# Gated recurrent audio block on one Trainium2 core: gated state in two groups, input differences moved beside the residual adds, the low part of the transposed norm ahead of the scans, first norm started for three tiles at once

## Chip, core and metric

One core of one Trainium2 chip runs the whole program. The metric is the device time of one execution in microseconds. Three runs of the kernel before took 630.98 to 632.09 us, median 631.71 us.

## What is computed

The input is 16 sequences of 375 frames with 256 features. The reference, cut to what matters:

```python
# tok: three shifted copies of the input, one product
x = concat([input[:, o:o + 369] for o in (0, 3, 6)], -1)
h = einsum('btd,od->bto', x, W) + b
# attn (gated recurrence) on layernorm(h)
gate, u = split(einsum('ntc,hc->nth', ln(h), Wi), 2)      # 384 each
u = depthwise_conv4(u) + conv_b
forget, inp = split(einsum('nth,gh->ntg', u, Wg) + bg, 2)
alpha = exp(-8 * softplus(forget_base) * sigmoid(forget))
xt = sqrt(1 - alpha**2 + 1e-6) * sigmoid(inp) * u
s[t] = alpha[t] * s[t-1] + xt[t]
h = h + einsum('nth,ch->ntc', gelu(gate) * s, Wo)
# ffn with binarized weights (mean(abs(w)) * sign(w)), hidden size 1024
h = h + gelu(ln(h) @ bw1.T + b1) @ bw2.T + b2
```

## The kernel before

Everything of one sequence stays on the chip. The 369 output frames are held as three tiles of 123 frames (frame rows on the partitions) where a norm or a residual is taken, and as 128 channels by 369 frames where the recurrence works; PE transposes between the two. Products that need more than one pass are split: ScalarE (ACT) writes a high part, VectorE (DVE) or POOL the low part (value minus high part), and PE multiplies high by high, high by low and low by high.

The work is a software pipeline written out by hand. Each engine has its own program, a loop over i from 0 to 15 (`body(i, p)`), and semaphores tie them. The order within an engine is the order of the code. In a steady step i (2 to 14) the engines work on these sequences:

- PE: `C_forget(i)`; `A(i+1)`, the tok product from five linear combinations of the shifted input; the transposes of the second norm of i-1; `C_input(i)`; E, the first ffn product of i-1, in two halves with the transposes of the first norm of i+1 between them; `B(i+1)`, which makes u and gate from `xa`; `D(i, i-1)`, the attention product from the gated state `y`; F, the second ffn product of i-1.
- ACT: tanh, exp and ln for decay and beta of i (with two loads of function tables), gelu of the ffn, `xa_parts` (high part of the transposed norm), `last_tap`, `y_part(i)` (L659, high part of the gated state), `ffn_hi` (L646), gelu of the gates, `terms_high(i+2)` (L526), `u_parts(i+1)`.
- DVE: outputs of tok for i+1 (`tok_outputs`) with the moments of the first norm (`moments`, `norm`), `input_term(i)` (L954), `scale_input` (L967), `recur` (three scans, L974) with `xa_low(i+1)` (L914) between the first and the second, `gated` (L980), `x_combine(i+2)` (L852 to L857), `y_low` (L985), `ffn_low` (L995) of two parts with the convolution (L929) between and behind them, `u_low` (L949), then `add_att(i)` (residual, L1002, with `bn_stats`, L1006, and the moments of the second norm, L890 to L900), `norm`, `scale_ffn(i-1)` (L1013).
- POOL (GpSimd): the powers that give 1/sqrt (`rsqrt`, L405), `x_differences(i+2)` (L382 to L386, five subtractions of shifted inputs into `v`), `terms_low(i+2)` (L391), `residual(i)` (L420) and `finish(i-1)` (L446).
- SP: the load of the input of i+3 and the store of the output of i-1, in that order.

`x_differences` waits for `xt_ready`, which DVE's `scale_input` raises. `x_combine` waits for all five differences, and `terms_high` (ACT) and `terms_low` (POOL) follow it; `A` of the next step reads their result. `D` waits for `y_lo`, `B` for `xa_lo`, `C_forget` for `u_lo` and E for `xb_lo` (the low part of the transposed second norm, `xb_low`, L960). Steps 0 and 1, which have other work in them, and step 15, which works chunk by chunk, have orders of their own. L1185 is the line of all split products, so that matmuls are told apart by the names of their tiles; L985's output is named `u_l`, since the gated state of one step lies in the place of u.

Of the kernel before, what the change touches and what calls it, by code (L numbers as in the profile page):

```python
# [33 lines left out]
NSEQ = 16  # L34
# [88 lines left out]
def tower(nc, xT, wtokT, wiT, wgT, woT, w1T, w2T, params, rows, out):  # L123
    with ExitStack() as ctx:
# [147 lines left out]

        def gated_parts(n):

            return (y0_h, y0_l) if at(n, 0) else (flat_uh, flat_ul)
# [5 lines left out]
        def state_by_tile():  # L281

            return state[:, :, :].rearrange("p a b -> p (a b)").rearrange("p (m s r) -> p s m r", s=NT, r=NR)

        def y_by_tile(y):

            return y.rearrange("p (s m r) -> p s m r", s=NT, r=NR)
# [70 lines left out]
        def _(pool):  # L358
# [17 lines left out]
            def x_differences(n, p):  # L376
# [3 lines left out]
                pool.wait_ge(xt_ready, n - 1)  # L380
# [3 lines left out]
                pool.tensor_tensor(v[:, 0], delays(x, 2), delays(x, 0), ALU.subtract).then_inc(x_diff, 1)  # L384
                pool.tensor_tensor(v[:, 3], delays(x, 2), delays(x, 1), ALU.subtract).then_inc(x_diff, 1)  # L385
# [22 lines left out]
            def residual(n, p):  # L408
# [16 lines left out]
            def body(i, p):  # L425
# [65 lines left out]
        def _(act):  # L491
# [80 lines left out]
            def gate_gelu(n, p, chunks=GATE_ORDER):  # L572
                act.wait_ge(gi_done, 6 * n + 2 * KH)
                need(act, y_ready, n - 1)
# [11 lines left out]
            def gates_tanh(n, ms=range(2 * KH)):  # L586

                for m in ms:
# [3 lines left out]
                    if m == KH:  # L592
                        need(act, y_lo, n)
# [55 lines left out]
            def y_part_chunk(n, c):  # L649

                act.wait_ge(y_ready, n + 1 + c)
# [102 lines left out]
        def _(dve):  # L754
# [222 lines left out]
            def gated(n, p):  # L977
                dve.wait_ge(scanned, 3 * n + 3)
                dve.wait_ge(gate_ready, 3 * n + 3)
                dve.tensor_tensor(state[:, :, :], state[:, :, :], gate[:, p], ALU.mult).then_inc(y_ready, 1)  # L980

            def y_low(n):
# [581 lines left out]
```

## Time and profile before

| | |
|---|---|
| median of 3 runs | 631.71 us |
| profiled execution, its time | 631.12 us |
| span of its trace | 629.3 us |
| PE busy | 586.5 us (93%) |
| weight loads (PEld) busy | 572.9 us (91%) |
| DVE busy | 537.3 us (85%) |
| ACT busy | 440.8 us (70%) |
| POOL busy | 244.9 us (39%) |
| mean granted TensorE clock | 0.986 |

The span runs from the first to the last instruction. Shares are averages over the whole span; a wait matters where it ends last. The names of tiles in the rows stand as output, an arrow, and inputs; a row with x3 merges three instructions in a row. POOL's spans are rough, and the ends of matmuls are modelled.

### The profile page before, as it was taken

How to read it: one execution, taken by the hardware profiler on the slowest of the kernel's cores; microseconds unless marked ns; L12 is line 12 of the kernel's file. 1: busy time of each engine (PE TensorE's matmuls, PEld its weight loads, DVE VectorE, ACT ScalarE, POOL GpSimd, SP SyncE). 2: the span in 40 equal slices, each digit the busy share in tenths (PEclk: the TensorE clock that was granted, in tenths of full speed). 3: DMA queues.
4: the chain of work that ended last, by engine and by line, in shares of the span. 5: the costliest groups of instructions: out<-in, count | busy, mean ns of one | idle time of the engine just before them, and what ended most of it. 6: DMA issues, size and time to landing. Idle time of an engine off the chain costs nothing.

```text
span 629.3 us, 10539 instructions
## 1 busy us (share of the span) xinstructions
PE 586.5 (93%) x3976; PEld 572.9 (91%) x3976; DVE 537.3 (85%) x1184; ACT 440.8 (70%) x646; POOL 244.9 (39%) x213
## 2 busy tenths in 40 slices
PE   8999699899999999999999999999999999999885
PEld 8899599899899998989899898989989898999885
DVE  5875879998998989898898989889998988988774
ACT  5687776767858595875859587685858678584852
POOL 4413422543354254345435334444523544410240
PEclk9998989899999999999999999999999999999998
DMA  8300000101001010100001010100101000000001
GB/s 322 128 1 26 0 1 1 49 1 38 13 3 47 1 50 2 43 8 19 30 2 50 1 48 2 29 23 1 50 0 49 2 13 14 1 25 1 26 1 48
DMA packets 5918, 18.38 MB, mean 29 GB/s; under 512 B 582, under 2 KB 951, under 8 KB 5484
## 3 DMA queue, kind: packets, MB, share of 16 engines
q1 hardware_dynamic: 5580, 17.43, 8.4%
q8 instruction: 31, 0.51, 0.3%
q10 hardware_dynamic: 288, 0.28, 0.3%
q14 instruction: 19, 0.16, 0.1%
HBM read 11.67 MB, written 6.05 MB: 28 GB/s over the span
## 4 chain that ended last, share of the span: by engine, by line
PE 33%; DVE 18%; issue 17%; ACT 16%; POOL 14%; DMA 1%; POOLq 0%; SPq 0%; DVEq 0%; ACTq 0%
PE ps L1185 33%; ACT decay L611 4%; POOL v L386 3%; DVE state L967 3%; ACT state L595 3%; DVE state L954 3%; POOL v L382 2%; POOL v L384 2%; DVE u_l L985 2%; POOL v L385 2%; ACT beta L626 2%; ACT L725 2%; ACT xb_h L604 1%; POOL v L383 1%; DVE v L852 1%
## 5 line engine op out<-in xcount | busy, mean ns | idle before, releaser
L1185 PE MATMUL ps<-u_h,wg_h 128*128 128x370 f32 x288 | 98.0, 340 | 1.1 <-DVE u_l L949 1.1
L405 POOL TENSOR_TENSOR rstd<-var_eps,mhalf 123x3 f32<-123x3 f32 (+2 forms) x46 | 35.9, 781 | 158.4 <-DVE var_eps L900 158.4
L1185 PE MATMUL ps<-u_l,wg_h 128*128 128x370 f32 x288 | 96.2, 334 | 0.0
L1185 PE MATMUL ps<-u_h,wg_l 128*128 128x370 f32 x288 | 95.9, 333 | 0.0
L1185 PE MATMUL ps<-xb_h,w_sign 128*128 128x370 f32 x256 | 87.8, 343 | 2.3 <-DVE xb_l L960 2.2
L1185 PE MATMUL ps<-w_sign,g_l 128*123 128x256 f32 x384 | 89.3, 281 | 0.0
L1185 PE MATMUL ps<-w_sign,g_h 128*123 128x256 f32 x384 | 89.1, 281 | 0.0
L1185 PE MATMUL ps<-xb_l,w_sign 128*128 128x370 f32 x256 | 86.1, 336 | 0.0
L391 POOL TENSOR_TENSOR v_l<-v,v_h 128x1230 fp32r<-128x1230 f32 x13 | 45.0, 3463 | 95.9 <-ACT v_h L526 95.9
L929 DVE SCALAR_TENSOR_TENSOR uc<-ps,par,uc 128x368 f32<-128x368 f32 (+2 forms) x144 | 77.0, 593 | 2.0 <-ACT uc L568 1.6
L637 ACT ACTIVATE g<-ps,par,alpha 128x369 f32<-128x369 f32 x128 | 75.3, 696 | 2.3 <-PE ps L1185 2.1
L1185 PEld LDWEIGHTS ps<-w_sign,g_l 128*123 128x123 f32 x384 | 69.2, 184 | 0.0
L1185 PEld LDWEIGHTS ps<-w_sign,g_h 128*123 128x123 f32 x384 | 69.1, 184 | 0.0
L1185 PE MATMUL ps<-xa_h,wi_h 128*128 128x370 f32 x192 | 65.0, 339 | 2.5 <-DVE xa_l L914 1.5
L1185 PE MATMUL ps<-xa_l,wi_h 128*128 128x370 f32 x192 | 63.8, 332 | 0.0
L595 ACT ACTIVATE decay<-ps,half_bg 128x369 f32<-128x369 f32 x48 | 26.7, 572 | 52.8 <-PE ps L1185 52.8
L1185 PE MATMUL ps<-xa_h,wi_l 128*128 128x370 f32 x192 | 63.7, 332 | 0.0
L995 DVE TENSOR_TENSOR g_l<-g,g_h 128x738 fp32r<-128x738 f32 (+1 forms) x36 | 54.7, 1523 | 6.1 <-ACT g_h L646 5.9
L584 ACT ACTIVATE u_h<-uc 128x369 fp32r<-128x369 f32 x48 | 23.3, 514 | 48.2 <-DVE uc L929 48.0
L1185 PEld LDWEIGHTS ps<-u_h,wg_h 128*128 128x128 f32 x288 | 54.8, 190 | 1.6 <-issue 1.0
L1185 PE MATMUL ps<-wo_h,u_h 128*123 128x256 f32 x135 | 39.3, 291 | 17.8 <-DVE u_l L985 15.6
L1185 PEld LDWEIGHTS ps<-u_l,wg_h 128*128 128x128 f32 x288 | 54.9, 191 | 0.0
(174 smaller groups left out, 1695.7 us busy)
## 6 DMA issues: line engine op xcount, KB each, us to landing
x_raw<-xT SPq DMA_DIRECT2D x16, 375.0 KB, 8.9
out<-sums SPq DMA_DIRECT2D x15, 369.0 KB
g<-wgT SPq DMA_DIRECT2D x1, 1152.0 KB, 10.7
sums<-w1T SPq DMA_DIRECT2D x1, 1024.0 KB, 6.2
g<-w2T SPq DMA_DIRECT2D x1, 1024.0 KB, 4.9
sums<-wtokT SPq DMA_DIRECT2D x2, 384.0 KB, 6.4
uc<-wiT SPq DMA_DIRECT2D x1, 768.0 KB, 8.5
beta<-woT SPq DMA_DIRECT2D x1, 384.0 KB, 7.8
```

What stands on the lines that cost most here:

```text
L386: pool.tensor_tensor(v[:, 4], delays(x, 3), delays(x, 2), ALU.subtract).then_inc(x_diff, 1)
L391: pool.tensor_tensor(v_l[:, :, :, :].rearrange("p j k t -> p (j k t)"), v[:, :, :, :].rearrange("p j k t -> p (j k t)"), raw(v_h[:, :, :, ...
L405: pool.tensor_tensor(rstd[which][0:TT, tiles], var_eps[which][0:TT, tiles], mhalf[0:TT, tiles], ALU.pow).then_inc(rstd_ready[which], 1)
L584: act.activation(u_h[:, c, 0:T], uc[:, n % 2, c], ACT.Copy).then_inc(u_hi, 1)
L595: act.activation(dst, ps[:, fg_banks(n)[m], 0:T], ACT.Tanh, scale=0.5, bias=half_bg[:, m:m + 1]).then_inc(tanh_ready, 1)
L611: act.activation(decay[:, n % 2, c], decay[:, n % 2, c], ACT.Exp, scale=decay_c[:, c:c + 1], bias=decay_c[:, c:c + 1]).then_inc(decay_read ...
L637: act.activation(g[:, c], ps[:, e_banks(n)[c], 0:T], ACT.Gelu, scale=alpha1[:, c:c + 1], bias=par[:, S_B1 + c:S_B1 + c + 1]).then_inc(g_re ...
L929: dve.scalar_tensor_tensor(out=uc[:, n % 2, c, d:T], in0=ps[:, BANK_U[c], 0:T - d], scalar=par[:, w:w + 1], in1=uc[:, n % 2, c, d:T], op0= ...
L954: dve.scalar_tensor_tensor(out=state[:, :, :], in0=state[:, :, :], scalar=1.0, in1=uc[:, n % 2], op0=ALU.add, op1=ALU.mult).then_inc(v_rea ...
L967: ins = dve.tensor_tensor(state[:, a:b], state[:, a:b], beta[:, a:b], ALU.mult)
L995: dve.tensor_tensor(g_l[:, a:b], g[:, a:b], raw(g_h[:, a:b]), ALU.subtract).then_inc(g_lo, 1)
L1185: ins = pe.matmul(acc, a, b, start=(first and k == 0), stop=(last and k == len(pairs) - 1))
```

## The change

- **Differences.** `x_differences` is cut in two. Its first three subtractions for sequence i+3 stand on POOL behind `terms_low(i+2)` and wait for `h2_ready`, the first tile of `add_att(i)`; the last two (`x_differences_late`) stand in `residual(i)`, behind the power and the wait for the second norm, ahead of the residual adds. The wait for `xt_ready` is gone. All five so run one step earlier. Step 1 makes the differences of 3 as a whole, and then begins those of 4.
- **xa.** In steps 2 to 14 `xa_low(i+1)` stands ahead of all three scans.
- **Gated state.** From sequence 2 on `gated`, `y_part` and `y_low` work on chunks 0 and 1 (738 columns) and then on chunk 2 (369). The first gating stands behind the second scan, the second behind the third. `x_combine` moves behind `y_low`. `D` waits for the first group at its first product and for the second at its third chunk. `y_before(n)` counts the groups.
- **First norm.** From step 2 on the moments of the three tiles are taken at once, behind `tok_outputs(i+1, 1)`, with one power and one norm, behind `xb_low`.

The diff, cut to its core:

```diff
@@ counting
+        def y_before(n):
+            return n if n <= 2 else 2 * n - 2
+        def y_groups(n):
+            return ((0, KH),) if n < 2 else ((0, 2), (2, KH))
@@ norm_step
-            return n + 1 if n < 2 else 2 * n - 1 + (tiles.stop == NT)
+            return n + 1 if n < 2 else n + 1 + (tiles.stop == NT) if n == 2 else n + 2
@@ POOL: x_differences, residual, body
-                pool.wait_ge(xt_ready, n - 1)
+                if n > DIRECT:
+                    pool.wait_ge(h2_ready, 3 * (n - 3) + 1)
                 x = x_raw[:, p]
                 pool.tensor_tensor(v[:, 1], delays(x, 3), delays(x, 1), ALU.subtract).then_inc(x_diff, 1)
                 pool.tensor_tensor(v[:, 2], delays(x, 4), delays(x, 2), ALU.subtract).then_inc(x_diff, 1)
                 pool.tensor_tensor(v[:, 0], delays(x, 2), delays(x, 0), ALU.subtract).then_inc(x_diff, 1)
+
+            def x_differences_late(n, p):
+                x = x_raw[:, p]
                 pool.tensor_tensor(v[:, 3], delays(x, 2), delays(x, 1), ALU.subtract).then_inc(x_diff, 1)
                 pool.tensor_tensor(v[:, 4], delays(x, 3), delays(x, 2), ALU.subtract).then_inc(x_diff, 1)
...
                     pool.wait_ge(xn2_ready, 3 * n + NT)
+                    if n + 3 < NSEQ:
+                        x_differences_late(n + 3, 1 - p)
...
-                if exists(i + 1) and not at(i, 0):
-                    rsqrt(i + 1, 0, slice(0, 2))
-                    rsqrt(i + 1, 0, slice(2, NT))
+                if at(i, 1):
+                    rsqrt(2, 0, slice(0, 2))
+                    rsqrt(2, 0, slice(2, NT))
+                elif exists(i + 1) and not at(i, 0):
+                    rsqrt(i + 1, 0)
...
+                if at(i, 1):
+                    x_differences(3, 1)
+                    x_differences_late(3, 1)
                 if not at(i, 0) and exists(i + 2):
-                    x_differences(i + 2, p)
                     terms_low(i + 2)
+                if not at(i, 0) and exists(i + 3):
+                    x_differences(i + 3, 1 - p)
@@ ACT: y_part
-                act.wait_ge(y_ready, n + 1)
-                need(act, att_done, 3 * n)
-                act.activation(y_by_tile(gated_parts(n)[0]), state_by_tile(), ACT.Copy).then_inc(y_hi, 1)
+                for k, (a, b) in enumerate(y_groups(n)):
+                    act.wait_ge(y_ready, y_before(n) + k + 1)
+                    if k == 0:
+                        need(act, att_done, 3 * n)
+                    act.activation(y_by_tile(gated_parts(n)[0], a, b), state_by_tile(a, b), ACT.Copy).then_inc(y_hi, 1)
@@ DVE: gated, y_low, body
+                dve.wait_ge(scanned, 3 * n + b)
+                dve.tensor_tensor(state[:, a:b], state[:, a:b], gate[:, p, a:b], ALU.mult).then_inc(y_ready, 1)
...
                     tok_outputs(i + 1, 0)
-                    moments(i + 1, 0, slice(0, 2))
                     tok_outputs(i + 1, 1)
+                    moments(i + 1, 0)
                     xb_low(i - 1)
-                moments(i + 1, 0, slice(2, NT))
-                norm(i + 1, 1 - p, 0, xn, xn1_ready, t1_done, slice(0, 2))
-                norm(i + 1, 1 - p, 0, xn, xn1_ready, t1_done, slice(2, NT))
+                    norm(i + 1, 1 - p, 0, xn, xn1_ready, t1_done)
...
-                recur(i, range(0, 1))
-                xa_low(i + 1, BANK_T1)
-                recur(i, range(1, KH))
-                gated(i, p)
-                if exists(i + 2):
-                    x_combine(i + 2, p)
-                y_low(i)
+                else:
+                    xa_low(i + 1, BANK_T1)
+                    recur(i, range(0, 2))
+                    gated(i, p, 0)
+                    recur(i, range(2, KH))
+                    gated(i, p, 1)
+                    y_low(i, 0)
+                    y_low(i, 1)
+                    if exists(i + 2):
+                        x_combine(i + 2, p)
@@ PE: D
-                        if t == 0 and (k == 0 or at(n, NSEQ - 1)):
-                            pe.wait_ge(y_lo, n + 1 + k)
+                        if t == 0 and at(n, NSEQ - 1):
+                            pe.wait_ge(y_lo, y_before(n) + 1 + k)
+                        elif t == 0 and k in [a for a, b in y_groups(n)]:
+                            pe.wait_ge(y_lo, y_before(n) + 1 + (k > 0))
```

How the order on DVE changes, from the scalings of a steady step to the first `ffn_low` (L967 and L991 are `scale_input`, L914 and L938 `xa_low`, L980 and L1006 `gated`, L985 and L1012 `y_low`, L852 to L857 and L876 to L881 `x_combine`, L995 and L1023 `ffn_low`). Before:

```order
L967 TENSOR_TENSOR state<-state,beta 128x369
L974 SCALAR_TENSOR_TENSOR state<-decay,state 128x369
L914 TENSOR_TENSOR xa_l<-ps,xa_h 128x369 x2
L974 SCALAR_TENSOR_TENSOR state<-decay,state 128x369 x2
L980 TENSOR_TENSOR state<-state,gate 128x1107
L852 SCALAR_TENSOR_TENSOR v<-v 128x2x246
L854 SCALAR_TENSOR_TENSOR v<-v 128x246
L857 SCALAR_TENSOR_TENSOR v<-x_raw,v 128x246
L985 TENSOR_TENSOR u_l<-state,u_h 128x1107
L995 TENSOR_TENSOR g_l<-g,g_h 128x2214
```

and of the change, the same place:

```order
L991 TENSOR_TENSOR state<-state,beta 128x369
L938 TENSOR_TENSOR xa_l<-ps,xa_h 128x369 x2
L998 SCALAR_TENSOR_TENSOR state<-decay,state 128x369 x2
L1006 TENSOR_TENSOR state<-state,gate 128x738
L998 SCALAR_TENSOR_TENSOR state<-decay,state 128x369
L1006 TENSOR_TENSOR state<-state,gate 128x369
L1012 TENSOR_TENSOR u_l<-state,u_h 128x3x246
L1012 TENSOR_TENSOR u_l<-state,u_h 128x3x123
L876 SCALAR_TENSOR_TENSOR v<-v 128x2x246
L878 SCALAR_TENSOR_TENSOR v<-v 128x246
L881 SCALAR_TENSOR_TENSOR v<-x_raw,v 128x246
L1023 TENSOR_TENSOR g_l<-g,g_h 128x2214
```

`xa_low` now stands ahead of the scans, and `x_combine` behind both subtractions of `y_low`.

POOL's order, from the power of the second norm on, over one steady step (L405 and L419 are the powers, L391 and L405 in the second list `terms_low`, L382 to L386 and L392 to L400 the differences, L420 and L436 the residual adds, L446 and L468 `finish`). Before:

```order
L405 TENSOR_TENSOR rstd<-var_eps,mhalf 123x3
L420 TENSOR_TENSOR sums<-h,row 123x256 x3
L446 TENSOR_TENSOR sums<-sums 123x768
L405 TENSOR_TENSOR rstd<-var_eps,mhalf 123x2
L405 TENSOR_TENSOR rstd<-var_eps,mhalf 123x1
L382 TENSOR_TENSOR v<-x_raw 128x246
L383 TENSOR_TENSOR v<-x_raw 128x246
L384 TENSOR_TENSOR v<-x_raw 128x246
L385 TENSOR_TENSOR v<-x_raw 128x246
L386 TENSOR_TENSOR v<-x_raw 128x246
L391 TENSOR_TENSOR v_l<-v,v_h 128x1230
```

and of the change:

```order
L419 TENSOR_TENSOR rstd<-var_eps,mhalf 123x3
L399 TENSOR_TENSOR v<-x_raw 128x246
L400 TENSOR_TENSOR v<-x_raw 128x246
L436 TENSOR_TENSOR sums<-h,row 123x256 x3
L468 TENSOR_TENSOR sums<-sums 123x768
L419 TENSOR_TENSOR rstd<-var_eps,mhalf 123x3
L405 TENSOR_TENSOR v_l<-v,v_h 128x1230
L392 TENSOR_TENSOR v<-x_raw 128x246
L393 TENSOR_TENSOR v<-x_raw 128x246
L394 TENSOR_TENSOR v<-x_raw 128x246
```

The differences now stand on both sides of the power of the second norm, and one power of the first norm is gone.

## Rows read from the trace of the kernel before

**Rows 1.** Waits, whole run: engine, line, releaser: us in total, times, longest.

```profile
PE ps L1185 <- DVE u_l L985: 15.6, 12, 1.4
...
PEld ps L1185 <- DVE xa_l L914: 5.4, 12, 0.5
```

**Rows 2.** Chain that ended last, in order of time, one step: start, us, what.

```profile
346.67 1.67 POOL v L386
```

**Rows 3.** Timeline of PE, same step: start, us, line, instruction, idle before, its releaser.

```profile
337.13 0.33 PE L1185 MATMUL ps<-xb_h,w_sign 128*128 128x370 f32 x1
...
343.49 0.44 PE L1185 MATMUL ps<-xa_h,wi_h 128*128 128x370 f32 x1
...
351.18 0.36 PE L1185 MATMUL ps<-wo_h,u_h 128*123 128x256 f32 x1 [1.34 <-DVE u_l L985]
...
360.14 0.34 PE L1185 MATMUL ps<-u_h,wg_h 128*128 128x370 f32 x1
360.31 0.33 PE L1185 MATMUL ps<-u_h,wg_l 128*128 128x370 f32 x1
```

**Rows 4.** Timeline of DVE, same step and the start of the next.

```profile
335.52 0.97 DVE L960 TENSOR_TENSOR xb_l<-ps,xb_h 128x369 fp32r<-128x369 f32 x2
...
339.31 1.31 DVE L954 SCALAR_TENSOR_TENSOR state<-state,uc 128x1107 f32<-128x1107 f32 x1 [0.96 <-ACT state L595]
...
342.07 0.93 DVE L974 TENSOR_TENSOR_SCAN state<-decay,state 128x369 f32<-128x369 f32 x1
...
343.80 2.46 DVE L974 TENSOR_TENSOR_SCAN state<-decay,state 128x369 f32<-128x369 f32 x2
...
346.29 1.55 DVE L980 TENSOR_TENSOR state<-state,gate 128x1107 f32<-128x1107 f32 x1
...
348.36 0.67 DVE L852 SCALAR_TENSOR_TENSOR v<-v 128x492 f32<-128x492 f32 x1 [0.52 <-POOL v L386]
...
349.73 1.30 DVE L985 TENSOR_TENSOR u_l<-state,u_h 128x1107 fp32r<-128x1107 f32 x1
...
351.27 2.47 DVE L995 TENSOR_TENSOR g_l<-g,g_h 128x2214 fp32r<-128x2214 f32 x1 [0.24 <-ACT g_h L646]
...
355.18 0.92 DVE L995 TENSOR_TENSOR g_l<-g,g_h 128x738 fp32r<-128x738 f32 x1
...
359.06 1.44 DVE L949 TENSOR_TENSOR u_l<-uc,u_h 128x369 fp32r<-128x369 f32 x3
...
362.52 0.17 DVE L890 TENSOR_TENSOR moment<-stats 123x6 f32<-123x6 f32 x1
...
375.68 1.31 DVE L954 SCALAR_TENSOR_TENSOR state<-state,uc 128x1107 f32<-128x1107 f32 x1 [0.96 <-ACT state L595]
```

**Rows 5.** Timeline of DVE in the step of sequence 14.

```profile
562.07 1.74 DVE L974 TENSOR_TENSOR_SCAN state<-decay,state 128x369 f32<-128x369 f32 x2
...
563.85 1.31 DVE L980 TENSOR_TENSOR state<-state,gate 128x1107 f32<-128x1107 f32 x1
```

**Rows 6.** Timeline of the DMA queue of SP, steady step.

```profile
333.34 0.33 SPq L315 DMA_DIRECT2D x_raw<-xT  x1
```

**Rows 7.** Timeline of ACT, steady step.

```profile
349.20 2.04 ACT L646 ACTIVATE g_h<-g 128x2214 fp32r<-128x2214 f32 x1
```

**Rows 8.** Timeline of POOL in the step of sequence 1.

```profile
68.21 2.14 POOL L420 TENSOR_TENSOR sums<-h,row 123x256 f32<-123x256 f32 x3 [12.63 <-DVE h L1002]
...
71.63 3.43 POOL L399 TENSOR_TENSOR sums<-g_h,g_l 128x1536 f32<-128x1536 f32 x1
```

**Rows 9.** Timeline of DVE in the step of sequence 1.

```profile
69.15 0.52 DVE L890 TENSOR_TENSOR moment<-stats 123x6 f32<-123x6 f32 x1
...
71.69 4.15 DVE L908 TENSOR_SCALAR xn<-h,mean,rstd 123x256 f32<-123x256 f32 x3 [0.18 <-POOL rstd L405]
```

**Rows 10.** Timeline of POOL, steady step.

```profile
344.14 1.33 POOL L384 TENSOR_TENSOR v<-x_raw 128x246 f32<-128x246 f32 x1
...
355.35 3.46 POOL L391 TENSOR_TENSOR v_l<-v,v_h 128x1230 fp32r<-128x1230 f32 x1 [7.02 <-ACT v_h L526]
```

More of the change, by code:

```diff
@@ L279, in y_tile, with state_by_tile, y_by_tile @@
             return y[:, (t * KH + k) * TT:(t * KH + k + 1) * TT]
[L281 to L287, printed above, removed]
+        def state_by_tile(a, b):
+            flat = state[:, :, :].rearrange("p a b -> p (a b)")
+            return flat.rearrange("p (m s r) -> p s m r", s=NT, r=NR)[:, :, a * NQ:b * NQ]
+        def y_by_tile(y, a, b):
+            return y.rearrange("p (s m r) -> p s m r", s=NT, r=NR)[:, :, a * NQ:b * NQ]
         def state_chunk_by_tile(c):
@@ L573, in gate_gelu @@
                 act.wait_ge(gi_done, 6 * n + 2 * KH)
-                need(act, y_ready, n - 1)
+                need(act, y_ready, y_before(n - 1))
                 for c in chunks:
@@ L592, in gates_tanh @@
                     if m == KH:
-                        need(act, y_lo, n)
+                        need(act, y_lo, y_before(n))
                     dst = decay[:, n % 2, m] if m < KH else state[:, m - KH]
@@ L649, in y_part_chunk @@
             def y_part_chunk(n, c):
-                act.wait_ge(y_ready, n + 1 + c)
+                act.wait_ge(y_ready, y_before(n) + 1 + c)
                 if c == 0:
@@ L975, in recur, with gated, y_low @@
                                            ALU.add).then_inc(scanned, 1)
[L977 to L982, printed above, removed]
-                dve.wait_ge(y_hi, n + 1)
+            def gated(n, p, k=0):
+                a, b = y_groups(n)[k]
+                dve.wait_ge(scanned, 3 * n + b)
+                if k == 0:
+                    dve.wait_ge(gate_ready, 3 * n + 3)
+                dve.tensor_tensor(state[:, a:b], state[:, a:b], gate[:, p, a:b], ALU.mult).then_inc(y_ready, 1)
+            def y_low(n, k=0):
+                a, b = y_groups(n)[k]
+                dve.wait_ge(y_hi, y_before(n) + k + 1)
                 yh, yl = gated_parts(n)
-                dve.tensor_tensor(y_by_tile(yl), state_by_tile(), y_by_tile(raw(yh)), ALU.subtract).then_inc(y_lo, 1)
+                dve.tensor_tensor(y_by_tile(yl, a, b), state_by_tile(a, b), y_by_tile(raw(yh), a, b),
+                                  ALU.subtract).then_inc(y_lo, 1)
             def ffn_low(n, half):
@@ L1084, in low_chunk @@
                 def low_chunk(c):
-                    dve.wait_ge(y_hi, n + 1 + c)
+                    dve.wait_ge(y_hi, y_before(n) + 1 + c)
                     dve.tensor_tensor(y_chunk_by_tile(flat_ul, c), state_chunk_by_tile(c),
@@ L1126, in body @@
                     tok_outputs(i + 1, 0)
-                    moments(i + 1, 0, slice(0, 2))
                     tok_outputs(i + 1, 1)
+                    moments(i + 1, 0)
                     xb_low(i - 1)
-                moments(i + 1, 0, slice(2, NT))
-                norm(i + 1, 1 - p, 0, xn, xn1_ready, t1_done, slice(0, 2))
-                norm(i + 1, 1 - p, 0, xn, xn1_ready, t1_done, slice(2, NT))
+                    norm(i + 1, 1 - p, 0, xn, xn1_ready, t1_done)
+                if at(i, 1):
+                    moments(2, 0, slice(2, NT))
+                    norm(2, 0, 0, xn, xn1_ready, t1_done, slice(0, 2))
+                    norm(2, 0, 0, xn, xn1_ready, t1_done, slice(2, NT))
                 if not at(i, 1):
@@ L1136, in body @@
                 scale_input(i, 2, 3)
-                recur(i, range(0, 1))
-                xa_low(i + 1, BANK_T1)
-                recur(i, range(1, KH))
-                gated(i, p)
-                if exists(i + 2):
-                    x_combine(i + 2, p)
-                y_low(i)
+                if at(i, 1):
+                    recur(i, range(0, 1))
+                    xa_low(i + 1, BANK_T1)
+                    recur(i, range(1, KH))
+                    gated(i, p)
+                    x_combine(3, 1)
+                    y_low(i)
+                else:
+                    xa_low(i + 1, BANK_T1)
+                    recur(i, range(0, 2))
[6 more added lines that the diff above has]
+                        x_combine(i + 2, p)
                 ffn_low(i - 1, 0)
```

## The prediction

> **What bounds the kernel now.** I read the waits of the whole run first. TensorE (PE) waits for two results of VectorE (DVE): 12 times, 15.6 us in all, for the low part of the gated state (`y_low`, L985), and 12 times, 5.4 us, at its weight loads for the low part of the transposed norm (`xa_low`, L914) [rows 1]. The chain in order of time then shows what makes the first one late in a steady step: it runs through the five input differences on POOL, the last from 346.67 for 1.67 us [rows 2], and not through the scans. `y_low` stands in DVE's program behind `x_combine`, which needs them.
>
> The timeline of PE gives the sizes. Before the first attention product (351.18) PE is idle 1.34 us. Matmuls start 0.17 apart and are shown as 0.34 long (360.14, 360.31), so that idle moves the next start by 1.50 [rows 3]. Before the first product of B (343.49) the weight load is idle 0.45 (5.4 over 12 [rows 1]), of which 0.14 lies inside PE's rhythm and 0.31 is lost. So PE stands still for 1.81 us of a step. A step is 36.37 us long (`input_term` at 339.31 and at 375.68) [rows 4]. PE cannot do it in less than 36.37 - 1.81 = **34.56 us**, but for 0.1 that the slow first matmul after each pause (0.44, 0.36) may give back.
>
> A second cycle runs over three engines: DVE from `input_term` (339.31) to `u_low` (359.06) [rows 4], PE with `C_forget` from 360.14 [rows 3], then ScalarE (ACT) with tanh, exp and ln up to the next `input_term` (375.68), 15.54 us after 360.14. If it stays above 34.56, it sets the step.
>
> **The change, part by part.**
>
> *Differences off the chain.* The same five POOL instructions for each sequence run one step earlier: three when the first tile of `add_att` is done, two behind the norm. `x_combine` no longer waits 0.52 for POOL. POOL also slowed DVE: the last two scans took 2.46 beside the differences, the gating 1.55 [rows 4]; in the step of sequence 14, which has no differences, 1.74 and 1.31 [rows 5]. That frees 0.72 + 0.24 more. DMA is no risk: a load of `x_raw` is issued at 333.34 [rows 6], and the differences that read it would begin near 360.9, 27 us later.
>
> *xa ahead of the scans.* `xa_low` moves to 342.07, right behind the scaling. Its ScalarE half is done by then or within some tenths. B then starts when PE's own queue lets it, and the 0.31 goes.
>
> *Gated state in two groups.* It adds one gating, one ScalarE copy and one subtraction. No row has them split 738/369. Below is 0 (less than the whole form is excluded, since the elements are the same), above 0.17, the length of the smallest DVE instruction (362.52 [rows 4]); I take 0.05 each, as the large forms are long by their elements. Two groups let the copy of the first two chunks run beside the third scan, so DVE does not wait for ScalarE ahead of `y_low`.
>
> *One three-tile norm.* It removes six DVE instructions of about 0.17 and one power on POOL. They lie ahead of `input_term`, where DVE waits 0.96 for ScalarE [rows 4]: gain nothing. If that wait were used up, they would be worth up to 0.6.
>
> *DVE's new walk*, from 342.07: first scan and xa 1.73 (to 343.80), two scans 1.78 (562.07 to 563.85), gating 1.31, `y_low` 1.30, `x_combine` 1.37 (348.36 to 349.73), the splits 0.1: 7.59. The first `ffn_low` starts at 349.66 in place of 351.27 [rows 4, 5]. It also needs ScalarE's high part of g, 2.04 long [rows 7]: that now starts behind the copy of the third chunk, half a microsecond after a gating that ends near 347.1, and ends near 349.65. The rest of the walk is as now, so `u_low` starts 1.61 earlier, at 357.45. `C_forget` needs its first chunk, about 0.55 later (358.0). The three-engine cycle becomes 358.0 + 15.54 - 339.31 = **34.23 us**, under PE's 34.56. PE gets to `C_forget` 1.81 earlier, at 358.33, with 0.3 to spare where it has 0.5 now. D starts near 349.4, and its `y_low` is done before. What is late next is nothing on the vector side; PE itself sets the step.
>
> *What the moved work meets.* Three differences start near 360.9 and take about 2.1, if they run like the residual adds, whose three took 2.14 beside `bn_stats` in the step of sequence 1 [rows 8]. They end near 363.0, while the moments of the second norm begin at 362.52 [rows 4]. In that early step the first moment beside the adds took 0.52 in place of 0.17 [rows 9]. I take 0.5 of delay for the second norm; the bounds are 0 and 1.9 (each difference 1.33, as beside a scan [rows 10], so that they end at 364.9; less 0.5 of what a moment can overlap). PE takes up `xb_low` at 337.13 [rows 3], and its first half is done near 336.1 (335.52 and half of its 0.97 [rows 4]): 1.0 of cover, so the cost is nothing. In the step of sequence 2 PE waits for this norm, so once 0.5. The two late differences, three adds and `finish` take at most 5.6 by the adds' rate; between the end of that norm and the next three-tile power lie about 6.3 (from 362.52 to the next `xb_low` at 371.9, less 2.8 for the norm, less 0.3). They fit.
>
> *One order on which this hangs.* POOL's `terms_low` (355.35, 3.46) begins 0.17 after DVE's second `ffn_low` (355.18, 0.92) [rows 4, 10]. Both follow the same ScalarE copy by fixed work, and in the new walk the first `ffn_low` is still released by that copy or within 0.1 of it. So I keep the order and the 0.92. The Trainium skill, page "SBUF — State Buffer", section "Who interferes with whom", says that a DVE instruction with two SBUF inputs and a GpSimd instruction that reads SBUF exclude each other, and that the one that issues first holds the port pair to its end. By that rule, 71.69 beside 71.63 agrees [rows 8, 9], and with the order turned round there is no gain: the third rival.
>
> **The sum.** Waits for `y_low`: 15.6, plus 12 times 0.16 of overlap: 17.5. Waits for `xa_low`: 12 times 0.31: 3.7. Together 21.2, less 0.5 in step 2: 20.7 us. The profiled execution took 631.12 us and becomes 610.4. The median of the runs, 631.71, lies 0.6 above it, so I predict **611.0 us**. Steps 0, 1 and 15 keep their order and give nothing.
>
> **Rivals.**
> 1. *The walk does not get shorter by the contention* (scans and gating stay at 2.46 and 1.55, by their place and not by POOL). The cycle is 34.23 + 0.96 = 35.19, the gain 1.18 in 12 steps, 14 us: 617. Against it: the two steps compared above. Any like loss on DVE has the same price. Chance 0.12.
> 2. *The differences crawl beside `add_att`.* The second norm comes 1.9 to 2.3 late, PE stands up to 1.3 at `xb_low`: 12 times 1.3 of the 20.7 are lost, 626. Against it: `add_att` reads PSUM for one input, and the adds beside `bn_stats` were not slowed. 0.05.
> 3. *Slower: `terms_low` gets in ahead of the second `ffn_low`.* The place is that pair; it decides when ScalarE gains 0.17 us on DVE. The model is the row in which a norm of three tiles took 4.15 behind a POOL add of 3.43 that had begun 0.06 before it [rows 8, 9]. `ffn_low` would stand some 2.7 us, the cycle would be 34.23 + 2.7 = 36.9, 0.5 over today's in 12 steps: 638. For it: the margin is thin, and `x_combine` now stands ahead of `ffn_low`. Against it: the margin is set by the same copy as today. 0.07.
> 4. *The pause only moves*, say to F's wait for the gates, and the time stays. 0.03.
>
> **Chances.** The forecast has 0.73; within it, faster restarts of PE may give 2 us and small pauses left at D or B take 2. With rival 1 this is 0.85, so the range is 608.3 to 618.5. A measurement of this kernel can tell about 0.2%, 1.3 us, from no change. Faster: 0.73 + 0.12 + 0.05 = 0.90. Same: 0.03. Slower: 0.07.
>
> **What would show it.** Right: steps of 34.4 to 34.7 us; no idle of PE before the first attention product and the first product of B; scans at about 0.87 each; the early differences at about 0.7; the first moment of the second norm stretched to about half a microsecond; the second `ffn_low` at 0.92 with `terms_low` behind it. Wrong: a wait of PE for `u_low` at `C_forget` (the walk is longer than I think), for `xb_low` at E (rival 2), or an `ffn_low` of some 3.5 us (rival 3).

## The result and the profile after

The changed kernel took **608.84 us** (median of 4 runs, 608.72 to 609.93) beside 631.75 us for the kernel before on the same chip: a ratio of 0.9643, 95% interval 0.9626 to 0.966. The forecast was 611.0 us, with a range of 608.3 to 618.5, so the median lies 0.5 above the lower bound. The profiled execution took 608.7 us. Where a step is given below, it is the mean of the ten from the `input_term` of sequence 3 to that of sequence 13, and rows show one of them.

Three lines of its page: the span, the busy time of each engine, and the shares of the chain by engine.

```profile
span 606.9 us, 10462 instructions
...
PE 581.8 (96%) x3976; PEld 575.5 (95%) x3976; DVE 524.4 (86%) x1132; ACT 443.2 (73%) x659; POOL 203.8 (34%) x200
...
PE 69%; DVE 11%; issue 10%; ACT 6%; POOL 2%; DMA 1%; SPq 0%; ACTq 0%; DVEq 0%; POOLq 0%
```

TensorE (PE) now has 69% of the chain and POOL 2%. PE's 581.8 us is 96% of the span, where it was 93%.

The chain in order of time over a little more than a steady step (start, us, what):

```profile
317.98 3.55 PE ps L1225 x30
321.53 0.63 PE ps L1297 x6
322.16 7.31 PE ps L1225 x43
329.47 0.63 PE ps L1297 x6
330.10 25.80 PE ps L1225 x184
355.90 0.11 PE ps L1297
```

There is nothing but PE in it, and the chain never leaves PE for `y_low` or `xa_low`: both waits of [rows 1] have gone. The same step on PE (last product of B, first of D, first of F, first of `C_forget`):

```profile
338.56 0.33 PE L1225 MATMUL ps<-xa_l,wi_h 128*128 128x370 f32 x1
338.72 0.28 PE L1225 MATMUL ps<-wo_h,u_h 128*123 128x256 f32 x1
...
341.92 0.28 PE L1225 MATMUL ps<-w_sign,g_h 128*123 128x256 f32 x1
...
347.60 0.34 PE L1225 MATMUL ps<-u_h,wg_h 128*128 128x370 f32 x1
```

No bracket stands behind any of the four, so PE is idle ahead of none. The step on DVE, from one `input_term` to the next:

```profile
328.77 1.31 DVE L978 SCALAR_TENSOR_TENSOR state<-state,uc 128x1107 f32<-128x1107 f32 x1 [1.14 <-ACT state L617]
...
331.41 0.98 DVE L938 TENSOR_TENSOR xa_l<-ps,xa_h 128x369 fp32r<-128x369 f32 x2
332.31 1.73 DVE L998 TENSOR_TENSOR_SCAN state<-decay,state 128x369 f32<-128x369 f32 x2
334.08 0.93 DVE L1006 TENSOR_TENSOR state<-state,gate 128x738 f32<-128x738 f32 x1
334.93 0.92 DVE L998 TENSOR_TENSOR_SCAN state<-decay,state 128x369 f32<-128x369 f32 x1
335.88 0.54 DVE L1006 TENSOR_TENSOR state<-state,gate 128x369 f32<-128x369 f32 x1
336.34 1.43 DVE L1012 TENSOR_TENSOR u_l<-state,u_h 128x738 fp32r<-128x738 f32 x2
337.70 0.65 DVE L876 SCALAR_TENSOR_TENSOR v<-v 128x492 f32<-128x492 f32 x1
...
339.07 2.47 DVE L1023 TENSOR_TENSOR g_l<-g,g_h 128x2214 fp32r<-128x2214 f32 x1
...
342.98 0.92 DVE L1023 TENSOR_TENSOR g_l<-g,g_h 128x738 fp32r<-128x738 f32 x1
...
346.86 1.44 DVE L973 TENSOR_TENSOR u_l<-uc,u_h 128x369 fp32r<-128x369 f32 x3
...
350.32 0.58 DVE L914 TENSOR_TENSOR moment<-stats 123x6 f32<-123x6 f32 x1
...
363.14 1.31 DVE L978 SCALAR_TENSOR_TENSOR state<-state,uc 128x1107 f32<-128x1107 f32 x1 [1.14 <-ACT state L617]
```

A step is 34.37 us (328.77 to 363.14), 2.00 under the 36.37 of [rows 4]; the means agree, 34.37 and 36.38. Both scans of the first group take 1.73 together, as in the step that had no differences [rows 5]; the gating is in two pieces of 0.93 and 0.54; nothing waits ahead of `x_combine` (337.70), and the first `ffn_low` starts 10.30 behind `input_term`, where it took 11.96. The second `ffn_low` is 0.92 long. POOL in that step:

```profile
322.50 1.87 POOL L468 TENSOR_TENSOR sums<-sums 123x768 f32<-123x768 f32 x1
...
343.14 3.48 POOL L405 TENSOR_TENSOR v_l<-v,v_h 128x1230 fp32r<-128x1230 f32 x1 [16.61 <-ACT v_h L548]
348.80 0.72 POOL L392 TENSOR_TENSOR v<-x_raw 128x246 f32<-128x246 f32 x1 [2.18 <-DVE h L1030]
...
353.63 0.63 POOL L399 TENSOR_TENSOR v<-x_raw 128x246 f32<-128x246 f32 x1 [1.18 <-DVE xn L932]
```

`terms_low` starts at 343.14, 0.16 behind the second `ffn_low` (342.98), so the order on which the forecast hung is kept, and by nearly the same margin as before (0.17). The three early differences take 0.72 each (348.80 and the two behind it) where they took 0.72 to 1.7 before (1.67 for the last in the chain's row [rows 2]). The late ones start at 353.63. The price is in DVE's row at 350.32: the first moment takes 0.58 instead of 0.17. PE doesn't feel it.

**Where the 22.4 us of span came from.** `input_term` of step 2 starts at 121.05 before and 121.13 after: the front gives nothing. That of step 3 is at 157.45 and 156.90, that of step 13 at 521.22 and 500.63: step 2 gives 0.6 and the ten steps from there 20.0, 2.00 each. Step 2 gives less because it had less to give. In the kernel before, PE was idle there for 0.80 ahead of D, where a steady step has 1.34, and not at all ahead of B:

```profile
132.97 0.35 PE L1185 MATMUL ps<-wo_h,u_h 128*123 128x256 f32 x1 [0.80 <-DVE u_l L985]
```

With the matmul before it at 131.85, where 0.17 is the rhythm, and the next one 0.07 late (133.16), that is 1.0 of pause. It goes, but PE enters the step 0.44 later than before (transposes at 113.47 instead of 113.03), since the norm is late there: 0.6 is left.

The first attention product of step 15 starts at 598.83 and 575.52, 23.3 ahead. Then 1.5 is lost: the first transposes behind it start at 607.57 and 585.76. The granted clock says why. Stretches of the last step after the change (busy time of PE, PEld, DVE, ACT, POOL, then the granted clock):

```profile
577.00:579.00 2.00, 1.88 (x12) 1.83 (x12) 1.28 (x3) 1.97 (x5) 0.00 (x0) 0.71 0.00 0
579.00:581.00 2.00, 2.00 (x11) 2.00 (x11) 0.42 (x1) 1.40 (x3) 0.00 (x0) 0.50 0.00 0
581.00:583.00 2.00, 2.00 (x18) 2.00 (x17) 1.49 (x5) 0.00 (x0) 0.00 (x0) 0.94 0.00 0
```

The granted clock is at its lower level, 1.2 GHz, from 579 to 581, and mixed on either side. It fell behind the pauses of PE ahead of the attention product (1.67 at 575.52). In the profile before, the same pause (1.70 at 598.83) was followed by a granted clock of 1.00 in every stretch from 600 to 608. So 1.5 us of the gain was lost in the profiled execution to the clock and not to the work being slower.

The loss is no accident of one execution. Of the twelve kernels with a trace here, each has a pause of 1.67 to 1.70 us ahead of this product. In ten of them, the changed kernel and all experiments but one, the clock is at its lower level for some time behind it. It is not in the kernel before and in the one with the differences back beside the scans, whose pause stands at 591.74:

```profile
593.00:595.00 2.00, 1.87 (x16) 1.66 (x15) 1.51 (x3) 1.97 (x4) 0.00 (x0) 1.00 0.00 0
```

Why it stays at 1.00 in these two is open.

The last 0.6 of the 22.4 lies behind all the computing: the last DVE instruction starts at 622.42 before and 600.64 after, and from there to the end of the span, with the last store, it is 6.9 and 6.3 us.

### The profile page after: what moved, and what is told of

It reads as the page before. It is cut to its first block, busy times and chain, and to the rows that moved or that the text cites. A ratio compares the mean times of both kernels' runs of the same rounds, so it can differ in the third digit from the quotient of the medians.

```text
span 606.9 us, 10462 instructions
## 1 busy us (share of the span) xinstructions
PE 581.8 (96%) x3976; PEld 575.5 (95%) x3976; DVE 524.4 (86%) x1132; ACT 443.2 (73%) x659; POOL 203.8 (34%) x200
## 4 chain that ended last, share of the span: by engine, by line
PE 69%; DVE 11%; issue 10%; ACT 6%; POOL 2%; DMA 1%; SPq 0%; ACTq 0%; DVEq 0%; POOLq 0%
PE ps L1225 66%; PE ps L1297 3%; DVE uc L953 2%; DVE xn L932 1%; DMA sums<-wtokT 1%; DVE state L998 1%; POOL rstd L419 1%; ACT g_h L668 1%; DVE state L1006 1%; ACT decay L633 1%; DVE state L991 1%; POOL v_l L405 1%; DVE g_l L1023 1%; ACT state L617 0%; DVE state L978 0%
## 5 line engine op out<-in xcount | busy, mean ns | idle before, releaser
L405 POOL TENSOR_TENSOR v_l<-v,v_h 128x1230 fp32r<-128x1230 f32 x13 | 44.4, 3416 | 213.1 <-ACT v_h L548 213.1
L1023 DVE TENSOR_TENSOR g_l<-g,g_h 128x738 fp32r<-128x738 f32 (+1 forms) x36 | 54.7, 1522 | 3.9 <-ACT g_h L668 3.7
L419 POOL TENSOR_TENSOR rstd<-var_eps,mhalf 123x3 f32<-123x3 f32 (+2 forms) x33 | 29.1, 883 | 81.8 <-DVE var_eps L924 81.8
L1225 PEld LDWEIGHTS ps<-u_h,wg_l 128*128 128x128 f32 x288 | 54.7, 190 | 0.0
```

Of the source, the lines that this page charges most:

```text
L405: pool.tensor_tensor(v_l[:, :, :, :].rearrange("p j k t -> p (j k t)"), v[:, :, :, :].rearrange("p j k t -> p (j k t)"), raw(v_h[:, :, :, ...
L419: pool.tensor_tensor(rstd[which][0:TT, tiles], var_eps[which][0:TT, tiles], mhalf[0:TT, tiles], ALU.pow).then_inc(rstd_ready[which], 1)
L1023: dve.tensor_tensor(g_l[:, a:b], g[:, a:b], raw(g_h[:, a:b]), ALU.subtract).then_inc(g_lo, 1)
L1225: ins = pe.matmul(acc, a, b, start=(first and k == 0), stop=(last and k == len(pairs) - 1))
```

## Experiments

Each starts from the change, except the one that says otherwise. Times are medians of 4 runs (5 for the last), ratios are to the kernel before on the same chip. All of them compute the whole reference. The columns of rows are start, us, engine, line, instruction, and idle time before it with its releaser.

**The differences back beside the scans.** All five again run for i+2, released by the scaling.

```diff
-                if n > DIRECT:
-                    pool.wait_ge(h2_ready, 3 * (n - 3) + 1)
+                pool.wait_ge(xt_ready, n - 1)
...
                 if not at(i, 0) and exists(i + 2):
+                    x_differences(i + 2, p)
+                    x_differences_late(i + 2, p)
                     terms_low(i + 2)
-                if not at(i, 0) and exists(i + 3):
-                    x_differences(i + 3, 1 - p)
```

> The change with the five differences back beside the scans (for the same sequence as before), everything else as changed. Theory (the differences hold DVE's second input port against the scans and so lengthen the three-engine cycle): the two scans and the gating stretched again by about 0.9 us in all, first ffn_low as much later, PE waits again for u_low at C_forget, steps of 35.1 to 35.3 us, 615 to 621 us in all. Rival (what helped was only that x_combine stands behind y_low, the port does not matter): steps as in the change, 34.4 us, 609 to 610 us.

Measured: 623.78 us (622.37 to 624.05), ratio 0.987 [0.9853, 0.9886]; a step of 35.79. DVE, POOL and PE in one step:

```profile
300.64 1.31 DVE L972 SCALAR_TENSOR_TENSOR state<-state,uc 128x1107 f32<-128x1107 f32 x1 [1.50 <-ACT state L611]
...
304.19 2.21 DVE L992 TENSOR_TENSOR_SCAN state<-decay,state 128x369 f32<-128x369 f32 x2
...
312.40 2.47 DVE L1017 TENSOR_TENSOR g_l<-g,g_h 128x2214 fp32r<-128x2214 f32 x1
```

```profile
304.22 1.39 POOL L392 TENSOR_TENSOR v<-x_raw 128x246 f32<-128x246 f32 x1
```

```profile
315.01 0.35 PE L1219 MATMUL ps<-w_sign,g_h 128*123 128x256 f32 x1 [0.79 <-DVE g_l L1017]
```

The loss is larger than the theory had it (615 to 621 us, steps of 35.1 to 35.3), and far from the rival's 609 to 610. The scans take 2.21 instead of 1.73 and the difference beside them 1.39 instead of 0.72: each engine is slowed by the other. `ffn_low` starts 11.76 behind `input_term` instead of 10.30. This walk is 1.46 longer, and it shows first at a place that the forecast does not name: F needs the first `ffn_low` at its own start. In the changed kernel that has 0.38 to spare (`ffn_low` runs 339.07 to 341.54, F starts at 341.92), and 1.46 less 0.38 is 1.08; the trace has 0.79 idle there, about 1.0 lost with the slow start. The other 0.4 is lost in small pieces: 0.3 at D (310.43 to 310.81 and a slow start) and 0.1 behind the first product of `C_forget`, where the expectation had the wait. Differences beside the scans cost 1.42 us of a step of the changed kernel.

**The differences moved, nothing else.** This one starts from the kernel before.

```diff
                 if not at(i, 0) and exists(i + 2):
-                    x_differences(i + 2, p)
                     terms_low(i + 2)
+                if not at(i, 0) and exists(i + 3):
+                    x_differences(i + 3, 1 - p)
```

(with the wait for `h2_ready`, and the two late ones behind the second norm, as in the change.)

> The kernel before with only the differences moved beside the residual adds. Theory: scans 1.74 and gating 1.31, y_low waits for ScalarE's copy instead of for POOL and ends 1.3 us earlier; the pause before the attention product falls from 1.34 to 0.0 to 0.1, the one before B stays at 0.3; steps of about 35.0 us, 613 to 617 us. Rival (the gain of the change comes from the two groups and from xa, the differences were hidden behind ScalarE's copy anyway): 0.4 us a step or less, 625 us or more.

Measured: 619.92 us (619.17 to 620.89), ratio 0.9817 [0.9802, 0.9832]; a step of 35.23, so 1.15 of the 2.00. The time is over what was expected (613 to 617): 12 times 1.15 would be 13.8, and 2.0 of it was lost ahead of the `input_term` of step 2 (123.04, where the kernel before has 121.05). DVE, three rows of one step:

```profile
293.91 0.83 DVE L901 TENSOR_TENSOR moment<-stats 123x4 f32<-123x4 f32 x1
...
299.26 1.30 DVE L965 SCALAR_TENSOR_TENSOR state<-state,uc 128x1107 f32<-128x1107 f32 x1
...
310.26 2.47 DVE L1006 TENSOR_TENSOR g_l<-g,g_h 128x2214 fp32r<-128x2214 f32 x1 [0.57 <-ACT g_h L657]
```

`input_term` at 299.26 has no bracket: DVE comes from its own queue, where it used to wait 0.96 for ACT [rows 4]. What bounds this kernel is DVE's list of work, with one detour over ACT: the first `ffn_low` at 310.26 waits 0.57 for the high part of g, which ACT can only write behind its copy of the whole gated state (the chain in order of time has it from 308.18, 2.05 long). One piece of the list is the two-tile moment at 293.91, 0.83 long beside POOL's `finish`. The other parts of the change shorten that walk; together they bring the other 0.86. Without the moved differences the same parts bring only 0.58 (36.38 to 35.80).

**One group for the gated state**, `x_combine` in the shadow of the copy.

```diff
-            return ((0, KH),) if n < 2 else ((0, 2), (2, KH))
+            return ((0, KH),)
...
                     xa_low(i + 1, BANK_T1)
-                    recur(i, range(0, 2))
+                    recur(i, range(0, KH))
                     gated(i, p, 0)
-                    recur(i, range(2, KH))
-                    gated(i, p, 1)
-                    y_low(i, 0)
-                    y_low(i, 1)
                     if exists(i + 2):
                         x_combine(i + 2, p)
+                    y_low(i, 0)
```

> The change with the gated state in one group again and x_combine in the shadow of ScalarE's copy; differences, xa and norm as changed. Theory: y_low waits for the copy and ends near 0.5 us after PE could begin D, ScalarE's high part of g starts 0.7 us later, the three-engine cycle is 34.8 us, steps of 34.8 to 34.95 us, 613 to 616 us. Rival (PE bound with room, groups give nothing): 609 us.

Measured: 615.92 us (615.68 to 617.41), ratio 0.9758 [0.9743, 0.9772]; a step of 34.98.

```profile
306.51 0.36 PE L1222 MATMUL ps<-wo_h,u_h 128*123 128x256 f32 x1 [0.40 <-DVE u_l L1012]
```

The wait for `y_low` is back, 0.40 at each D, where `y_low` begins at 304.99, 9.0 behind `input_term`, against 7.57 with two groups. The groups, with `x_combine` behind them, are worth 0.61 of a step.

**`xa_low` between the first and the second scan.**

```diff
+                    recur(i, range(0, 1))
                     xa_low(i + 1, BANK_T1)
-                    recur(i, range(0, 2))
+                    recur(i, range(1, 2))
```

> The change with xa_low between the first and the second scan again. Theory: the first product of B waits 0.1 to 0.3 us a step, steps of 34.5 to 34.7 us, 610 to 613 us. Rival (the earlier start of everything else hides it): 609 us, no idle before B.

Measured: 614.36 us (612.26 to 614.85), ratio 0.9722 [0.9703, 0.9741]; a step of 34.78, 0.40 longer. The expectation, 610 to 613 us, was too small in most runs.

```profile
299.42 0.44 PE L1226 MATMUL ps<-xa_h,wi_h 128*128 128x370 f32 x1 [0.15 <-DVE xa_l L938]
```

The first product of B waits for `xa_low` again, starts 0.48 behind the matmul before it (298.94) where the rhythm is 0.17, and the next follows 0.27 later instead of 0.17. 0.31 and 0.10 make 0.41.

**The first norm in two and one tiles.**

```diff
                     tok_outputs(i + 1, 0)
+                    moments(i + 1, 0, slice(0, 2))
                     tok_outputs(i + 1, 1)
-                    moments(i + 1, 0)
                     xb_low(i - 1)
-                    norm(i + 1, 1 - p, 0, xn, xn1_ready, t1_done)
+                    moments(i + 1, 0, slice(2, NT))
+                    norm(i + 1, 1 - p, 0, xn, xn1_ready, t1_done, slice(0, 2))
+                    norm(i + 1, 1 - p, 0, xn, xn1_ready, t1_done, slice(2, NT))
```

(with POOL's power in two parts, too.)

> The change with the moments, the power and the norm of the first norm in two pieces (two tiles, then one) again. Theory (they lie in DVE's wait for ScalarE): DVE's wait ahead of input_term shrinks from 1.1 to about 0.5 us, steps stay at 34.4 us, 608.3 to 609.9 us. Rival (the six instructions push xb_low or input_term): up to 0.6 us a step, up to 616 us.

Measured: 610.93 us (609.54 to 611.99), ratio 0.9664 [0.9647, 0.9681]; steps of 34.5 and 34.6 in turn, 34.54 in the mean. Theory (steps of 34.4, up to 609.9 us) missed; what the rival named happened, at a smaller price.

```profile
325.51 0.81 DVE L912 TENSOR_TENSOR moment<-stats 123x4 f32<-123x4 f32 x1
...
330.85 1.31 DVE L976 SCALAR_TENSOR_TENSOR state<-state,uc 128x1107 f32<-128x1107 f32 x1
```

The early moment takes 0.81, since POOL's `finish` (324.45, 1.85) is still running: both end at 326.3. The three-tile norm takes its moments later (3.96 ahead of `input_term`, here 5.34), 0.44 behind the end of `finish` in the changed kernel (322.50 and 1.87, moments at 324.81), at 0.17 for the first. With this and the six extra instructions `input_term` at 330.85 has lost its wait for ACT (1.14 in the changed kernel). Per step this is 0.17, in 12 steps 2.0, and the medians differ by 2.1. The intervals of the two ratios overlap, so the length of the step and the row at 325.51 show it, and the times alone would not.

**Rival 3, made to happen.** ACT writes the high part of the terms ahead of the second part of g.

```diff
-                ffn_hi(i - 1, 1)
                 if exists(i + 2):
                     terms_high(i + 2)
+                ffn_hi(i - 1, 1)
```

> The change with ScalarE's terms_high ahead of ffn_hi of the second part, so that POOL's terms_low begins before DVE's second ffn_low: the third rival made to happen. Theory (the first of the two to issue holds the port to its end): ffn_low about 3 us long instead of 0.92, u_low 2.2 to 2.8 us later, PE idle at C_forget, steps of 36.2 to 36.9 us, 630 to 638 us. Rival (both run beside each other, only ScalarE's order counts): ffn_low at 0.92 and 0.2 to 0.3 us later, 609 to 612 us.

Measured: 635.87 us (634.8 to 636.91), ratio 1.0066 [1.0046, 1.0086]; a step of 36.50. DVE, POOL and PE:

```profile
321.64 2.97 DVE L1023 TENSOR_TENSOR g_l<-g,g_h 128x738 fp32r<-128x738 f32 x1
```

```profile
320.98 2.84 POOL L405 TENSOR_TENSOR v_l<-v,v_h 128x1230 fp32r<-128x1230 f32 x1 [15.86 <-ACT v_h L548]
```

```profile
324.66 0.38 PE L1225 MATMUL ps<-w_sign,g_h 128*123 128x256 f32 x1 [1.21 <-DVE g_l L1023]
```

With POOL first by 0.66 us, `ffn_low` takes 2.97 instead of 0.92 and ends 0.8 behind POOL's instruction, as if it had run almost wholly behind it. POOL's own takes 2.84, where it took 3.48 as the second of the two. PE waits 1.21 for `ffn_low` in F and 0.41 at `C_forget`. This order makes the kernel slower than the one before, by 0.7%: small, but clear of the noise. So the gain of the change hangs on an order that is kept by a margin of 0.16 us. The Trainium skill, page "SBUF — State Buffer", section "Who interferes with whom", says that the first of the two to issue holds the shared port pair for its whole length; the pair 320.98 and 321.64 agrees.

**All five differences behind the second norm.**

```diff
                     if n + 3 < NSEQ:
+                        x_differences(n + 3, 1 - p)
                         x_differences_late(n + 3, 1 - p)
```

(and not behind `terms_low`.)

> The change with all five differences behind the second norm instead of three of them beside the residual adds of DVE. Theory: the first moment of the second norm is back at 0.17 us, but POOL's finish then ends about 7.2 us after that norm and holds the moments of the first norm by about 0.9 us, which DVE's wait ahead of input_term (1.1 us) just takes; steps 34.4 us, 608 to 610 us. Rival (the place beside the residual adds is needed): steps of 34.6 us or more, 611 us or more.

Measured: 613.17 us (613.02 to 614.37), ratio 0.9712 [0.9699, 0.9725]; steps of 34.4 and 35.1 in turn, 34.75 in the mean. The rival was right. DVE and PE in a step of the longer kind:

```profile
326.53 1.61 DVE L913 TENSOR_TENSOR moment<-stats 123x6 f32<-123x6 f32 x1
```

```profile
329.26 0.43 PE L1224 MATMUL ps<-xb_h,w_sign 128*128 128x370 f32 x1 [0.36 <-DVE xb_l L983]
```

The three more differences push the adds and `finish` late (326.25, 1.86), and a moment of 123 by 6 elements takes 1.61, to the end of `finish`. `xb_low` behind it comes late for E. So the half microsecond that the early differences cost at the second norm is the cheap place.

**What is left in the steps ahead.** PE is idle in the step of sequence 1, behind the same kind of block as in [rows 8, 9]. PE in the changed kernel:

```profile
75.37 1.12 PE L1297 MATMUL ps<-ident,xn 123*128 123x123 f32 x6 [4.08 <-DVE xn L932]
77.94 0.65 PE L1225 MATMUL ps<-xb_h,w_sign 128*128 128x370 f32 x1 [1.45 <-DVE xb_l L984]
```

Two edits, one at a time. The first moves step 1's `mix_weights` on DVE from behind the scans to ahead of `xa_low`; the second moves POOL's `tok_sums` behind the powers of the norms of step 1.

```diff
                     recur(i, range(0, 1))
+                    mix_weights()
                     xa_low(i + 1, BANK_T1)
```

> The change with the five weight mixes of step 1 on DVE moved from behind u_low into DVE's wait for the transposed norm in the same step. Theory (what is left of PE's pauses around 105 to 115 us hangs on DVE's queue in step 1): second norm of step 1 about 3 us earlier, pauses of 1.0 and 2.4 us on PE and the half clock behind them gone, 603 to 606 us. Rival (the mixes are blocked by POOL's differences and push xa_low, which PE then waits for): 608 to 611 us.

Measured: 606.87 us (606.6 to 608.06), ratio 0.9611 [0.9596, 0.9625]. The wait of 2.38 at step 2's transposes became 0.49, but PE now waits 1.52 ahead of B at 88.01. The time lies between the theory's 603 to 606 and the rival's 608 to 611: part of the pause went and part moved.

```diff
                     residual(0, 0)
-                    tok_sums()
...
+                    pool.wait_ge(xn1_ready, 3 * NT)
+                    tok_sums()
```

> The change with POOL's tok_sums of step 1 (3.4 us) moved behind the power and norm for sequence 2. Theory (it blocks the second norm of sequence 0, for which PE stands 4.1 us near 71 to 75 us): that norm takes 1.1 in place of 4.15 us, PE's pause falls to about 1 us and the half clock behind it goes, 603 to 607 us; the block then falls on the input scaling, where DVE has 1.5 to 3 us to spare. Rival (the block only moves and PE waits for xa_low instead): 608 to 610 us.

Measured: 607.03 us (606.56 to 607.93), ratio 0.9611 [0.9597, 0.9626]. DVE:

```profile
72.55 1.06 DVE L933 TENSOR_SCALAR xn<-h,mean,rstd 123x256 f32<-123x256 f32 x3 [0.17 <-POOL rstd L419]
...
77.74 4.67 DVE L992 TENSOR_TENSOR state<-state,beta 128x738 f32<-128x738 f32 x2
```

The norm takes 1.06 instead of 4.15, but the scaling now meets `tok_sums` (77.91, 4.11) and takes 4.67: a block that was moved, not removed. 2.24 of it is back on PE ahead of B at 84.25. The time is at the theory's upper end (607), with the wait that the rival named.

The last version keeps the first of the two and cuts `tok_sums` into three pieces, each put where DVE waits or reads PSUM; step 1's differences are spread as well, and the residual adds of sequence 0 go behind `terms_low`.

```diff
                 if at(i, 1):
-                    residual(0, 0)
-                    tok_sums()
+                    tok_sums(0, y_ready, 1)
+                    tok_sums(1, y_lo, 1)
+                    x_differences(3, 1, (0,))
+                    tok_sums(2, v_ready, 2)
+                    x_differences(3, 1, (1, 2))
...
                     terms_low(i + 2)
+                if at(i, 1):
+                    residual(0, 0)
```

> The change with the weight mixes early, tok_sums of step 1 in three pieces placed where DVE waits or reads PSUM, the differences of sequence 3 spread over the same places, and the residual adds of sequence 0 moved behind terms_low. Theory (what is left of PE's pauses before step 2 is POOL holding DVE's second input port and DVE's queue): the norm of sequence 0 takes 1.1 in place of 4.15 us, PE's pauses of 4.1, 1.4 (before step 2's first products) and 1.0, 2.4 us mostly go, and with them the half clock behind them; 7 to 9 us less than the change, 600 to 602 us. Rival (these pauses hang on ScalarE's chain in step 1, and only move): 604 to 608 us.

Measured: 602.75 us (601.47 to 604.09, 5 runs), ratio 0.9544 [0.9527, 0.956]. It beats both kernels, by 4.6% and about 1%. PE:

```profile
71.64 0.98 PE L1300 MATMUL ps<-ident,xn 123*128 123x123 f32 x6 [0.51 <-DVE xn L935]
74.21 0.41 PE L1228 MATMUL ps<-xb_h,w_sign 128*128 128x370 f32 x1 [1.58 <-DVE xb_l L987]
...
82.34 0.43 PE L1228 MATMUL ps<-xa_h,wi_h 128*128 128x370 f32 x1 [1.80 <-DVE xa_l L941]
```

The 4.08 of PE's wait is 0.51. From 60 to 120 us, in five stretches of 12 us, the granted clock is 0.89, 0.96, 0.90, 1.00, 1.00 here, and 0.90, 0.72, 1.00, 1.00, 0.86 in the changed kernel. The median lies 0.75 above the expected 600 to 602; the row at 82.34 names a cost that was not counted: 1.80 ahead of B. DVE's five `mix_weights` instructions run from 78.75 to the start of `xa_low` at 81.74 without a pause, so B waits for them.

## Why the prediction was right, and where it was off

*What bounds the kernel*: right. Both waits went, and each part has its share of the step by experiment: 1.42 for the differences, 0.61 for the groups, 0.40 for `xa_low`, 0.17 for the norm, each taken out of the changed kernel alone. They add up to 2.60 and not to 2.00: the parts share limits, as the differences show, which are worth 1.15 alone and 1.42 as the last part missing.

*PE's own step*: the term that was mis-sized. 34.56 was the forecast, 34.37 was measured. Each removed pause gave back its idle time and also the slow starts behind it: 0.10 at B by the row at 299.42, and 0.08 at D (306.51, where the second matmul follows at 306.71 and the rhythm is 0.12). The forecast named 0.1 in all for this and counted none. In the eleven steps that have both pauses, 3 to 13, this is 11 times 0.19, 2.1 us.

*The sum*: 20.7 of gain forecast, 22.4 measured. By the rows the forecast's terms fall on the steps like this: 0.5 on step 2 (0.80 and 0.16 at D, less 0.5 for the norm), 19.9 on steps 3 to 13 (1.81 each), 0.3 on step 14 (B). Measured were 0.6, 22.0 and 0.7. The 2.1 more in the middle are the slow starts; in step 14 a small wait at D went, too (568.19, 0.07 idle, 0.3 with its slow start). The front lost 0.1. Step 15, which the forecast had at nothing, lost 1.5 to the clock, and the end behind the last instruction gave 0.6. Together 1.7 more.

Some of this is luck. The 0.6 at the end has nothing to do with the change as far as the rows show. And without the clock's 1.5 us the profiled execution would have taken about 607.2, which is below the range: its lower bound allowed 2 us for faster restarts and nothing for a clock that falls in the last step.

*The three-engine cycle*: 34.23 forecast. In the changed kernel the first chunk of `u_low` ends near 347.4 (346.86, 0.54 long) and `C_forget` starts at 347.60: 0.2 of slack, so about 34.17. The second `ffn_low` starts 14.21 behind `input_term`, where it took 15.87, so the walk is 1.66 shorter and the forecast had 1.61.

*Differences beside `add_att`*: 0.5 of delay forecast, 0.41 measured (0.58 less 0.17), no cost to PE. The one time that it had to cost, at step 2, PE's wait for the norm rose from 2.02 to 2.38, 0.36 for 0.5 forecast.

*One three-tile norm, "gain nothing"*: wrong. With the differences moved, it is what keeps the moments out of POOL's `finish`. The cover of 0.96 that the forecast named is used up without it, and the "up to 0.6" for that case was never counted: it is 0.17 of a step.

*Rival 3*: its mechanism is real, and its price was near (638 forecast, 635.87 measured; steps of 36.9 and 36.50). The stand was 2.05 (2.97 less 0.92) and not 2.7, and PE met it first in F and not at `C_forget`. The forecast took the 2.7 from a norm, a `TENSOR_SCALAR`, since no row had two subtractions in that order. The rival did not come true in the change, and the rows agree with the reason given: ACT's copy of the first part of g ends at 339.04 (336.97, 2.07), the first `ffn_low` starts at 339.07, and the margin stayed (0.17, 0.16). *Rival 1*: the scans are slow by POOL and not by their place, as the experiment with the differences back shows. *Rival 2*: it did not happen; the early differences ran at 0.72 each, the adds' rate.

*What was not foreseen*: F's wait for the first `ffn_low`, with 0.38 of slack, is the next stop of the vector walk after `C_forget`'s 0.2; and the clock in the last step.

Not settled: why the clock falls in the last step in ten of the twelve traces and not in the other two. No experiment took that pause away or held the clock fixed, and the runs without a trace can't be told apart: the mean granted clock of the changed kernel's four lies between 0.981 and 0.986.

## What to carry to other kernels

DVE and POOL don't just slow each other here: with `ffn_low` and `terms_low` as with the small moments, the one that started first held the other up to near its own end. Before moving work on POOL, list what DVE runs beside it in the new place, and for each pair which comes first and by how much. A small instruction is no safe neighbour, a PSUM reader was. And when a pause of PE is removed, count the slow matmuls behind it, too.

## What the runs showed of the hardware

- A DVE instruction of 123 by 6 elements took 0.17 alone, 0.58 beside a short POOL difference and 1.61 beside a long POOL add. Each time it ended within 0.03 us of POOL's instruction (350.90 and 350.88, 328.14 and 328.11), as the one of 123 by 4 did in the kernel with the norm split (326.32 and 326.30). DVE's reads of PSUM with the same neighbours kept their 0.42 and 1.08.
- The block goes both ways. POOL's difference took 0.72 or 1.39, its `terms_low` 2.84 as the first and 3.48 as the second, DVE's `ffn_low` 0.92 as the first and 2.97 as the second.
- A pause of 1.7 us on PE in the last step was followed by the lower clock level in ten of twelve traces (0.50 from 579 to 581 in the changed kernel) and by none in two.
- Where PE's first matmul started 0.31 late, it was shown as 0.44 long instead of 0.33, and the next start came after 0.27 instead of 0.17.
